# Slots' tokens found by a map turned round on chip, experts' results added into the output in memory, group joints rearranged

### Which function is being tuned?

```python
# ahead: x += cond. attention; x += small ffn; x3 = x + xcond(layernorm(x), cond, ctx)
h1 = adaln(x, t, norm1_w, norm1_b)
x = mha(h1, h1, ...) + x                 # 16 heads of 64
h2 = adaln(x, t, norm2_w, norm2_b)
x = mha(h2, context, ...) + x
h3 = adaln(x, t, norm3_w, norm3_b)
x = glu_ff(h3, ff_w1, ff_b1, ff_w2, ff_b2) + x
# experts, on xf = layernorm(x3); N = 4096 tokens, capacity = int(1.25 * N / E) = 640
topw, topi = jax.lax.top_k(softmax(xf @ router_w.T), 2)
order = jnp.lexsort((-fw, fe))           # by expert, largest weight first
keep = rank < capacity
disp = jnp.zeros((E, capacity + 1, D)).at[se, pos].set(xf[st])[:, :capacity]
eo = einsum(silu(disp @ wg) * (disp @ wu), wd)          # 256 -> 1024 -> 256
contrib = gathered * (sw * keep)[:, None]
out = x3 + jnp.zeros_like(xf).at[st].add(contrib)
```

### What does the change do?

The routing no longer writes rows out. x3 is stored straight into the output and its normed rows into a second tensor, group by group. A map from slot to token is made on chip: each token place becomes a one-hot row on VectorE, and 64 matmuls sum token number, weight and a filled mark into [slot within block, block]; 48 more rows with one-column matmuls give unused slots a spare token, whose weight is zero. Every expert gathers its 5 tiles of normed rows by indirect DMA, its results are scaled by the slot's weight where they leave PSUM, and 5 indirect DMAs with addition, one after another, add them into the output. The last stage is gone, and so are the zeros written at the start. The expert loop is written out. In the main loop the second lane's first norm moves from the joint into slots 0 to 2, the turning and routing of the group before from slots 2 to 6 into 5 to 7, unit 0 of the feed-forward from slot 31 to 30, the second norm is taken lane by lane, and one-element ScalarE instructions with Gelu and Exp stand ahead of the first real ones.

```diff
-                act.wait_ge(zero_tile, 1)
-                act.wait_ge(row_loaded, 16)
-                for i in range(ZERO_DMAS):
-                    n = min(ZERO_ROWS, TRASH - i * ZERO_ROWS)
-                    act.dma_start(disp[i * ZERO_ROWS:i * ZERO_ROWS + n, :].rearrange("(p r) d -> p (r d)", p=P),
-                                  zero_rows[:, 0:n * D // P]).then_inc(zeroed, 16)
...
         def turns_busy(s):
-            return s < 2 or s == 3 or 8 <= s <= 12 or s >= 15
+            return s <= 5 or 8 <= s <= 12 or s >= 15 and s != SL - 2
 
         def qk_bank(s):
-            return bank[5] if s == 1 else bank[4]
+            return bank[2] if s == 1 else bank[4]
 
...
                     sp.wait_ge(x3_ready, g + 1)
-                    sp.dma_start(x3_tiles[:, GT * g:GT * (g + 1), :], z[:, :, :]).then_inc(x3_stored, 16)
+                    sp.dma_start(out_tiles[:, GT * g:GT * (g + 1), :], z[:, :, :]).then_inc(x3_stored, 16)
+
+                def store_x3n(g):
+                    sp.wait_ge(x3_normed, g + 1)
+                    sp.dma_start(x3n_tiles[:, GT * g:GT * (g + 1), :], ctx_nat[:, :, :]).then_inc(x3n_stored, 16)
...
                 def x2_power():
-                    pool.wait_ge(varB_ready, var.next())
-                    pool.tensor_tensor(x2_rstd[:, :], x2_var[:, :], minus_half[:, 0:1].to_broadcast([P, 2 * GT]),
-                                       ALU.pow).then_inc(x2_scaled, 1)
-
-                def save_x3(g):
-                    pool.wait_ge(x3_normed, g + 1)
-                    pool.tensor_tensor(attn[:, GT * D * g:GT * D * (g + 1)], flat(ctx_nat),
-                                       ones[:, 0:1].to_broadcast([P, GT * D]), ALU.mult).then_inc(x3_saved, 1)
+                    for l in two:
+                        part = slice(2 * BT * l, 2 * BT * (l + 1))
+                        pool.wait_ge(varB_ready, var.next())
+                        pool.tensor_tensor(x2_rstd[:, part], x2_var[:, part], minus_half[:, :], ALU.pow).then_inc(x2_scaled, 1)
 
...
+                    if s == 2:
+                        lane_hi(6 * g + 2, 1, 7)
+                    if g and s in (5, 6):
+                        turned_x3(g - 1, s - 5, 7)
...
+                    if s == SL - 1:
+                        unit(g, 1)
+                        unit(g, 2)
+                    o_hi(g, s)
+                    if s == SL - 2:
+                        act.activation(warm[:, 2 * g:2 * g + 1], ones[:, 0:1], ACT.Gelu)
+                        unit(g, 0)
...
-                    if s == SL - 1:
-                        unit(g, 0)
-                        unit(g, 1)
-                        unit(g, 2)
...
                 def begin(g):
                     lane_hi(6 * g + 1, 0, 4)
...
-                    lane_hi(6 * g + 2, 1, 5)
...
                     if g < G - 1:
+                        act.activation(warm[:, 2 * g + 1:2 * g + 2], ones[:, 0:1], ACT.Exp)
                         begin(g + 1)
...
-                    if g and s == 2:
+                    if s == 1:
+                        turn_first(g, 1, 7)
+                    if g and s == 5:
                         pe.wait_ge(x3_normed, g)
                         turn_tiles(ctx_nat, 0, 7).then_inc(x3_turned, 1)
-                    if g and s == 4:
+                    if g and s == 6:
                         pe.wait_ge(x3T_saved, DK * (g - 1) + 1)
                         turn_tiles(ctx_nat, 1, 7).then_inc(x3_turned, 1)
-                    if g and s == 6:
+                    if g and s == 7:
                         pe.wait_ge(x3T_saved, DK * g)
                         route(7)
                     if s + 2 < SL:
                         if s:
                             pe.wait_ge(o_ready, N)
                         else:
-                            pe.wait_ge(h_ready, 6 * g + 2)
+                            pe.wait_ge(x2_scaled, 2 * g + 2)
...
                     last.then_inc(v_done, 1)
-                    pe.wait_ge(h_ready, 6 * g + 2)
...
                         if more and u == 14:
-                            turn_firsts(g + 1)
+                            turn_first(g + 1, 0, 4)
...
                         qk_lo(g, s + 3)
                     if s == SL - 1:
                         more = g < G - 1
-                        for u in range(3):
-                            gated(g, u)
-                            if more:
-                                narrow(g + 1, range(4 + u, 5 + u))
-                            gated_lo(g, u)
+                        gated(g, 1)
+                        if more:
+                            narrow(g + 1, range(4, 5))
+                        gated_lo(g, 1)
+                        gated(g, 2)
+                        if more:
+                            narrow(g + 1, range(5, 6))
+                        gated_lo(g, 2)
                     o_lo(N)
                     if q:
                         turn_step(g, q - 1, j)
-                    elif g:
+                    else:
                         if j == 0:
+                            first_norm(g, 1)
+                        elif j == 1:
+                            modulate(6 * g + 2, 0, 7, GB * g + 1)
+                        elif j == 2:
+                            lane_lo(6 * g + 2, 1, 7)
+                        elif j == 3 and g:
                             stats_of(range(GT), of(z))
-                        elif j == 1:
+                        elif j == 4 and g:
                             apply_to(range(GT), of(z), of(ctx_nat), x3_normed)
-                        elif j == 7:
+                        elif j == 5:
+                            x2_apply(g)
+                        elif j == 7 and g:
                             save_logits(g - 1, 7)
-                    if s == 3:
-                        x2_apply(g)
                     if g < G - 1:
                         if s in (15, 16):
                             add_x1(g + 1, s - 15)
...
                             x1_apply(g + 1, s - 21)
                         if s == 29:
                             narrow(g + 1, range(0, 2))
-                        if s == 30:
-                            narrow(g + 1, range(2, 4))
+                    if s == SL - 2:
+                        more = g < G - 1
+                        gated(g, 0)
+                        if more:
...
-                def x2_stats(g):
-                    added()
-                    for t in range(GT):
+                def x2_stats(g, l):
+                    r, part = slice(BT * l, BT * (l + 1)), slice(2 * BT * l, 2 * BT * l + BT)
+                    scaled = slice(2 * BT * l + BT, 2 * BT * (l + 1))
+                    dve.wait_ge(z_own, zo.now())
+                    dve.memset(mdiff2[:, r], 0.0)
+                    for t in lane_tiles(l):
...
-                    dve.tensor_scalar(x2_var[:, GT:2 * GT], x2_var[:, 0:GT], 1.0 + EPS, -EPS, ALU.mult,
+                    dve.tensor_scalar(x2_var[:, scaled], x2_var[:, part], 1.0 + EPS, -EPS, ALU.mult,
                                       ALU.add).then_inc(varB_ready, 1)
+
+                def scale_at(t, second):
+                    at = 2 * BT * (t // BT) + BT * second + t % BT
+                    return x2_rstd[:, at:at + 1]
 
                 def x2_apply(g):
...
                         add_x2(g + 1, 0)
                     gated_lo(g, 11)
                     if more:
+                        x2_stats(g + 1, 0)
+                    gated(g, 12)
+                    if more:
                         add_x2(g + 1, 1)
-                        x2_stats(g + 1)
-                    gated(g, 12)
                     gated_lo(g, 12)
                     gated(g, 13)
                     if more:
-                        first_norms(g + 1)
+                        first_norm(g + 1, 0)
                     gated_lo(g, 13)
+                    if more:
+                        x2_stats(g + 1, 1)
...
-                pool.wait_ge(slots_ready, 4)
-                for t in range(NT):
-                    for slot in (slot1, slot2):
-                        pool.indirect_dma_start(disp[:, :], bass.IndirectOffsetOnAxis(ap=slot[:, t:t + 1], axis=0),
-                                                attn[:, t * D:(t + 1) * D], None).then_inc(scattered, 16)
-                pool.wait_ge(scattered, 16 * 2 * NT)
...
                     pe.matmul(bank[3][:, 0:NT * E], ones[:, :], src, start=True, stop=True).then_inc(pre_done, 1)
+                for n in range(SPARES):
+                    e, k = divmod(n, SPARE_T)
+                    pe.wait_ge(place_ready, n + 1)
+                    pe.matmul(bank[6][:, e:e + 1], at_row[n % RING_A], token_f[:, k:k + 1], start=(n == 0),
+                              stop=(n == SPARES - 1), skip_group_check=True).then_inc(inverted, 1)
+                for n in range(PLACED):
+                    at = SPARES + n
+                    pe.wait_ge(place_ready, at + 1)
```

(212 more changed lines are left out.)

127 lines of the change are left out of this document (44 added, 83 removed).

### What did one profiled run look like?

One profiled execution on the slowest core, in us unless ns is written; L12 is line 12 of the kernel. 1 busy time (PEld: TensorE's weight loads), 2 busy tenths in 40 slices (PEclk: granted clock), 3 DMA queues, 4 the chain that ended last, 5 costly groups with the idle time before them and its releaser, 6 DMA issues. The chain is left out here.

```text
span 2860.5 us, 51481 instructions
## 1 busy us (share of the span) xinstructions
PE 2396.7 (84%) x19475; PEld 2115.3 (74%) x19475; DVE 1863.0 (65%) x5135; ACT 1494.6 (52%) x4431; POOL 523.8 (18%) x393
## 2 busy tenths in 40 slices
PE   7728999999999899999999999999997203999960
PEld 5517888888788888888788888878887203999960
DVE  4556777777777777777777777777775721554523
ACT  1135675666667566666756656675674001444520
POOL 4440011001001100100110010001000243233226
PEclk9858999999999999999999999999998556999985
DMA  8722224324322432432242243224224013223226
GB/s 291 242 82 96 83 82 155 104 82 136 116 89 78 160 104 82 141 111 82 89 153 99 82 146 113 82 89 148 89 89 135 21 64 116 93 95 112 75 89 164
DMA packets 143373, 319.05 MB, mean 112 GB/s; under 512 B 16256, under 2 KB 80040, under 8 KB 143152
## 3 DMA queue, kind: packets, MB, share of 16 engines
q1 hardware_dynamic: 125696, 288.45, 30.2%
q0 software_dynamic: 6144, 16.79, 2.2%
q10 hardware_dynamic: 11312, 10.86, 1.2%
HBM read 275.53 MB, written 40.52 MB: 110 GB/s over the span
## 5 line engine op out<-in xcount | busy, mean ns | idle before, releaser
L853 ACT ACTIVATE arena<-bank,nmx 128x256 f32<-128x256 f32 x1024 | 480.2, 484 | 58.7 <-DVE nmx L1288 57.5
L1044 PE MATMUL bank<-parts 128*128 128x256 f32 x3072 | 416.4, 286 | 25.8 <-DVE parts L1283 25.8
L1044 PEld LDWEIGHTS bank<-parts 128*128 128x128 f32 x3072 | 389.9, 193 | 30.7 <-DVE parts L1283 29.3
L859 ACT ACTIVATE arena<-bank 128x512 f32<-128x512 f32 x456 | 251.4, 598 | 288.4 <-PE bank L1074 288.4
L1297 DVE TENSOR_SCALAR arena<-arena,rrec 128x256 f32<-128x256 f32 x1024 | 326.8, 361 | 18.0
L1288 DVE TENSOR_REDUCE nmx<-bank 128x2 f32<-128x512 f32 x512 | 333.1, 683 | 3.1
L725 POOL TENSOR_TENSOR rstd<-veps,minus_half 128x2 f32<-128x2 f32 (+1 forms) x56 | 42.8, 764 | 1420.7 <-DVE veps L246 1420.7
L1074 PE MATMUL bank<-ident,arena 128*128 128x128 f32 x2048 | 279.7, 280 | 12.7 <-DVE arena L1297 12.7
L1082 PE MATMUL bank<-arena 128*64 128x256 f32 x2048 | 277.5, 391 | 12.7 <-ACT arena L864 12.4
L1065 PEld LDWEIGHTS bank<-parts 64*128 64x128 f32 x3072 | 199.5, 187 | 105.0 <-issue 90.3
L1065 PE MATMUL bank<-parts 64*128 64x256 f32 x3072 | 252.2, 297 | 9.9 <-ACT arena L853 9.9
(11 more groups left out here) (251 smaller groups left out, 3699.2 us busy)
## 6 DMA issues: line engine op xcount, KB each, us to landing
parts<-cut_tiles SPq DMA_DIRECT2D x384, 512.0 KB, 3.5
cut_tiles<-parts SPq DMA_DIRECT2D x24, 512.0 KB, 4.0
ctx_nat<-in_ctx_dram SPq DMA_DIRECT2D x16, 512.0 KB, 4.4
attn<-in_L_ffn_wg_dram SPq DMA_DIRECT2D x7, 1024.0 KB, 4.9
attn<-in_L_ffn_wu_dram SPq DMA_DIRECT2D x7, 1024.0 KB, 7.0
attn<-in_L_ffn_wd_dram SPq DMA_DIRECT2D x7, 1024.0 KB, 5.4
xg<-in_x_dram SPq DMA_DIRECT2D x12, 512.0 KB, 4.7
dispatched<-arena ACTq DMA_DIRECT2D x11, 512.0 KB, 8.6
```

Of the source, the lines that this page charges most:

```text
L853: last = act.activation(probs[N % 2][u][:, t, :], bank[u][:, t * S:(t + 1) * S], ACT.Exp, bias=nmx[:, u, t:t + 1], accum_out=rsum[:, u, t: ...
L859: act.activation(pT[u][:, :, :], bank[2 + u][:, :].rearrange("p (k q) -> p k q", k=BT), ACT.Copy).then_inc(pT_saved, 1)
L1044: last = pe.matmul(b[:, w * S:(w + 1) * S], tile[i][:, w, k, :], src[j][:, k, cols], start=(k == 0 and n == 0), stop=(k == DK - 1 and n == 2))
```

### How long did it take before?

| what | us |
|---|---|
| time, median of 3 (2860.75 to 2865.4) | 2863.96 |
| the profiled execution, its own time | 2862.24 |
| its span | 2860.5 |

### What was expected?

PE was taken to bound the main loop and experts, other engines the stretches between and behind them. From 2864 us, 70 at the end, 20 in the dispatch and 35 in the loop came off: 2739 us, range 2705 to 2780.

### What happened to the run time?

Faster: a run takes 4.8% less time than it did.

The changed kernel takes 2727.14 us (median, 2723.36 to 2733.16) beside 2864.68 us before: a ratio of 0.9524, 95% interval 0.9504 to 0.9544, or 137.5 us less.

| stretch, by its marks | before, us | after, us | difference |
|---|---|---|---|
| start to the end of the main loop's last matmul | 2198.7 | 2177.2 | -21.5 |
| to the last rank (VectorE's product with the kept mask) | 109.5 | 110.3 | +0.8 |
| to PE's restart for the first expert | 98.5 | 62.9 | -35.6 |
| to the end of the last expert's matmuls | 360.9 | 361.4 | +0.5 |
| to the end | 92.9 | 14.2 | -78.7 |

A forecast was written before the change was run, and what follows sets the result against it.

The forecast's parts named there:

- The end: Behind the last expert's output: the 64 indirect reads go, some 20 us stay of 92, 70 us less.
- the 20 us that were to stay: Behind the last expert: five serial adds in memory, the first starting while PE still makes later tiles.
- the 4 to 6 forecast: Price in us of one add in memory; a read and its adds took about 4 us from issue.
- The strongest way to slower: Expert stage: serial adds of 12 us make POOL need 80 us an expert, about 2990 us; slower in all 0.03.
- 7 and 12 us an add: Expert stage: at 7 PE waits about 10 us an expert, near 2800 us; at 12 about 2990 us.
- The dispatch: First indirect write to PE's restart: 93 us plus 5 for slot numbers become 76 us, 20 less.
- the price of the matmuls: Dispatch: 64 new matmuls of 120 columns at 0.5 us each, 32 us.
- somewhat more if PE's clock rises: Dispatch: the saving could exceed 20 us should PE run at a higher clock; no size given.
- The 48 one-column ones: Dispatch: 48 new rows, each with a one-column matmul, at some 0.3 us each, 14 us.
- VectorE's small work: Dispatch: new small VectorE instructions, about 17 us.
- the gathers with what stands around them: Dispatch: five gathers and their landing take 10 us, the end of the stretch 3.
- The main loop: Group joints, where PE waits 22.3 us for h: a lane begun alone and less ScalarE and VectorE work give 35 us.

### Why the prediction held, and where its terms were off

The forecast was 2739 us (2705 to 2780), and the kernel takes 2727.14 us where it took 2864.68. Main cause of the 137.5 us: indirect DMAs that POOL issued one by one while PE stood still are gone or run under PE's work. Of 92.9 us behind the last expert's matmuls 14.2 are left, and of 98.5 us between the ranking and the first expert 62.9. A run with the rearranged loop alone took 2844.1 us beside 2862.15; about 117 us are the memory part's. How these divide between dispatch and end is read from the traces and was not tried apart.

**The end: forecast 70 us less, measured 78.7.** The mechanism was right. The 64 reads were bound by POOL's issue, 1.28 us from one to the next on average: with 32 of them left out the kernel before took 2824.1 us, 38 us less, where a bound by bytes would have given about 23 us, a quarter of the stage. The mis-sized term is the 20 us that were to stay. The last expert's adds took 4.0 us each, the low end of the 4 to 6 forecast, and with the first add starting inside PE's last 14.6 us, 14.2 us stay. A fit in the Trainium skill (DMA: Bandwidth & Descriptors, section "Anatomy of one DMA — SWDGE (gpsimd) path") gives a DMA issued by GpSimd 2.0 us plus its bytes at 436 GB/s; that would be 2.3 us, by estimate, for a tile of 131 kB. The adding scatters here do not agree with it: 4.0 us from one to the next, and that decides.

**The strongest way to slower: serial adds that fill POOL.** The forecast named 7 and 12 us an add as prices at which PE would wait. It did not happen, but it was near: most adds took about 4 us, the first add of each of the first six experts 6.4 to 7.5. In these experts of 44.5 us POOL stood idle for only 2.3 to 4.1 us between its last add and the next cut of weights. With every tile added twice the kernel took 2850.7 us, and PE waited in six experts for POOL's cut, 13.8 us on average. The adds cost nothing only as long as POOL's round (two cuts, five gathers, five adds) is shorter than PE's.

**The dispatch: forecast 20 us less, measured 35.6.** The mis-sized term is the price of the matmuls: 64 with 120 columns were put at 0.5 us each, 32 us, from two of 256 columns that ran at a granted clock of 0.50 (1.2 GHz). They took 17.5 us, 0.27 us each. Up to 2325 us the clock was 0.50, and they took about 0.4 us each; from 2328 us on it was 1.00 (2.4 GHz), and they took 0.21. So the forecast's "somewhat more if PE's clock rises" came true and made the larger part of this term's 14.5 us, some 8 by estimate (64 times 0.4 us less the 17.5). The 48 one-column ones were under-priced instead: 20.6 us in place of 14, 0.43 us each, at clock 0.50; about 3 of the 20.6 ran beside VectorE's next work, so 17.8 lay on the way. At the same clock one column and 120 columns thus cost nearly the same, and the weight loads were busy for almost all of both stretches (20.55 of 20.64 us, 17.27 of 17.46). VectorE's small work took 13.8 us where 17 were forecast, and the gathers with what stands around them 13.5 where 13 were.

**The main loop: forecast 35 us less, measured 21.5 in the trace and 18 alone.** The forecast held that a lane begun alone, with less work for ScalarE and VectorE there, would shorten the joints. What failed in it is a term put at nothing: the one-element Exp that the diff sets at each joint. With it the joints gave nothing back: PE waited 22.3 us for the cut h (the new group's first input) at 14 places before and 22.8 us at 7 after. One lane's wait was saved, and the other's grew from 1.3 to 3.3 us, because the Exp, with its table load of 1.28 us, stands between ScalarE's last copy of the old group and its copy of the new h. Without that one instruction the kernel takes 2706.7 us, 20 us less. PE then waits 12.3 us at the seven joints, 1.5 us less at each, and behind the wait its clock stays at the upper level at five of them (1.00 granted over the last joint, 0.91 with the Exp), which is worth 8.4 us more in all. In the kernel before, the clock fell at four of the seven joints (0.91 granted in the 20 us around them, 1.00 at the others), in the changed one at all seven. So the joints do get shorter by the new order, by some 19 us in all, once the Exp is out of them; the loop's stretch is then 42 us shorter than before, beyond the 35 forecast. The load itself then runs 7 us later, in ScalarE's wait for the first row maxima, where it costs nothing. The Trainium skill (ScalarE: Activation LUTs, section "What ACT_TABLE_LOAD costs") states about 1.28 us for the load and a drain of 1.38 us with every switch to another table set. The first agrees with the trace. The second does not show here: from the end of the copy before to the start of the copy behind the load are 1.42 us, the one-element instruction included.

What the loop did gain came from elsewhere. Of the 21.5 us, 2.1 were there before the first group began, and 3.9 came at the first group's start, where there is no Exp. The other 15.5, about 2 us a group, fit two short waits of PE that vanished, 5.2 us in slot 28 and 9.6 us in slot 31. With the four relus of slot 28 back ahead of ScalarE's copy of o (the slot's attention output), 5.2 us of waits returned and the kernel took 2733.0 us. With unit 0 back in slot 31 and the Gelu table loaded there and not in slot 30, 2.8 us of waits returned and it took 2731.7 us. The intervals of both times overlap that of the changed kernel, so these two readings rest on the waits. What removed the other 6.8 us of slot 31's waits is open: ScalarE's copy of o ahead of the relus in slots 30 and 31, and the copy of the probabilities given to VectorE in slot 30, were not tried alone.

The loop was over-forecast by 13.5 us, the end and the dispatch under-forecast by 8.7 and 15.6. The three misses add up to 38 us and the sum missed by only 12, since they partly cancelled. That part of the hit is luck.

### What carries over to other kernels?

Where a stage consists of indirect DMAs, count them and multiply by POOL's issue interval. Here 64 writes and 64 reads became 40 gathers and 40 adds; all but the first five gathers and the last few adds run under PE, and that was worth most of both stages, until the issuing engine's round reaches the length of the round that it hides under. A table load put ahead "to warm it" belongs where its engine waits anyway; look for the engine's last idle time before the first use and not for the first free place in program order. A wait of PE can be paid twice, when the clock falls behind it: read the granted clock and the duration of the matmuls behind the wait, too, at every joint and not at one.

### What was not expected of the hardware?

- Of an indirect DMA with addition of 128 rows of 1 KB, the next dependent one could be issued 4.0 us after it at the end of the kernel; without dependence, gathers were issued every 1.25 us.
- The first add of an expert took longer in the first six experts: 6.4 to 7.5 us from its issue to the next one's (2409.75 to 2416.19 in the first), and 4.1 us in the last two. In those six a load of 1 MB of weights was issued 0.1 us ahead of it (2409.62) and took 5.6 us to land; the last two have none. They have no gathers ahead of them either, but the DMA engines were idle for the 3.6 us before the load (share 0.00), so the gathers had landed. That points to the load; no run parts the two.
- Behind a wait of 3.26 us PE ran six matmuls in 1.48 us that take 0.88 us otherwise. Behind one of 1.75 us it ran them in 0.88 us at the last joint, and in 1.45 us at the second: the same wait did not always bring the clock down.
- 48 fp32 matmuls with one column took 0.43 us each at a granted clock of 0.50, and 64 with 120 columns about 0.4 us at 0.50 and 0.21 us at 1.00.
